# Blocks that end without GpSimd's drain, two sort passes with one block boundary less, and layer zero's order, basis and weights made inside its own block

### What does this kernel compute?

```python
edge_index = jnp.stack([src, dst])            # row = src, col = dst in layers 0 and 3
h = jnp.maximum(_layernorm(x, axis=-1), 0.0)
x = x + _L0_gnn_ref(h, edge_index, edge_attr_2, L0_gnn_weight)   # out[row] += sum_k t[e,k] * (h[col] @ w[k]), t = hat(attr0) x hat(attr1), 16 terms
h = jnp.maximum(_layernorm(x, axis=-1), 0.0)
x = x + _L1_gnn_ref(h, edge_index, ...)       # MLP on nodes, MLP on h[src], summed by dst, MLP, tanh
h = jnp.maximum(_layernorm(x, axis=-1), 0.0)
x = x + _L2_gnn_ref(h, edge_index, edge_type_8, ...)  # two relational layers, mean by dst and type
h = jnp.maximum(_layernorm(x, axis=-1), 0.0)
x = x + _L3_gnn_ref(h, edge_weight, src, dst) # four times: y[row] = sum of w * y[col]
```

### What was edited?

1. `Phase.block()` opens its blocks with `no_gpsimd_drain=True`. A block then ends in the same barrier, but GpSimd's sequencer doesn't drain ahead of it. In the built program GpSimd's drains go from 29 to 5 (of which the branch that this input doesn't take holds some). The five are one at the start and the four in `recycle`, whose block is opened by itself and keeps its drain.
2. `reload_phase` is gone. The high `sort_pass` begins with the same DMA and the same three VectorE instructions, in its own block.
3. The pieces of the first normalization move by one place: piece 0 lies in turn 0, and piece 7 behind the turns, where before piece 0 lay ahead of them.
4. `order_phase`, `basis_phase` and "pad0" become parts of layer zero's block. `order_part` makes `a_gather` first, straight from the loaded records, and GpSimd's gathers wait for that alone (`ready=gathered`). TensorE waits for `wpad`, once, ahead of its first transposition. The hat functions lie in `msgs` instead of tiles of their own, and ScalarE's last step is cut in two.
5. "order_b" comes behind `carry_part` and ahead of `fold_part`. Its records are loaded into the room of `basis`, so SyncE waits for the last scan before it, and everything SyncE issues later (the loads of `fold_part` among it) waits too.

```diff
     def block(self):
-        return self.ctx.enter_context(self.nc.Block())
+        return self.ctx.enter_context(self.nc.Block(no_gpsimd_drain=True))
...
         @block.vector
         def _(dve):
+            if reload is not None:
+                dve.wait_ge(loaded, 16)
+                nc.vector.tensor_copy(ki[:], rec[:, :, 0]).then_inc(read, 1)
+                dve.wait_ge(read, 1)
+                nc.vector.tensor_scalar(ki[:], ki[:], LO_BITS, None, ALU.logical_shift_right).then_inc(read, 1)
+                dve.wait_ge(read, 2)
+                nc.vector.tensor_scalar(minus_digit[:], ki[:], -1.0, None, ALU.mult).then_inc(read, 1)
+                dve.wait_ge(read, 3)
...
-            if norm:
-                for step in norm.dve(dve, 0):
-                    step()
...
             turns(dve, rank_columns)
+            if norm:
+                for step in norm.dve(dve, TURNS):
+                    step()
...
+        if reload is not None:
+            @block.sync
+            def _(sp):
+                sp.dma_start(rec[:], reload.rearrange("(p j) w -> p j w", j=COLS)).then_inc(loaded, 16)
...
-    reload_phase(nc, s, "reload_" + n, rec, halfway)
-    sort_pass(nc, s, "high_" + n, rec, s["minus_hi"], s["base_hi"], HI, out, False, normed=normed)
+    sort_pass(nc, s, "high_" + n, rec, s["minus_hi"], s["base_hi"], HI, out, False, normed=normed, reload=halfway)
...
+def order_part(st, block, nc, s, name, table, o, payload, room, free=None):
...
+    @block.sync
+    def _(sp):
+        if free is not None:
+            free(sp)
+        sp.dma_start(rec, rows).then_inc(landed, 16)
+        sp.wait_ge(cleared, 2)
+        by_part(sp, before[1:P, :], rows[0:P - 1, COLS - 1, :], edges)
+        by_part(sp, after[0:P - 1, :], rows[1:P, 0, :], edges)
+
+    @block.vector
+    def _(dve):
+        nc.vector.memset(before[:], -1.0).then_inc(cleared, 1)
+        nc.vector.memset(after[:], -1.0).then_inc(cleared, 1)
+        c = Chain(dve, own)
+        dve.wait_ge(landed, 16)
+        nc.vector.tensor_copy(o["gather"][:, 0:COLS], rec[:, :, 1]).then_inc(gathered, 1)
...
+        dve.wait_ge(edges, 64)
...
+    return gathered
...
     @block.gpsimd
     def _(pool):
+        if ready is not None:
+            pool.wait_ge(ready, 1)
+            pool.sem_inc(tick, 1)
...
-        order_phase(nc, s, "order_a", sorted_src, by_src, [(weight[:], 2), (attr[:], (3, 5))])
-        order_phase(nc, s, "order_b", sorted_dst, by_dst, [(kind[:], 2)])
...
+                number_part(block, nc, room)
+                gathered = order_part(st, block, nc, s, "order_a", sorted_src, by_src, [(weight[:], 2), (attr[:], (3, 5))], room)
+                loaded = pad_part(st, block, nc, "pad0", [wpad[:]],
...
+                basis_part(st, block, nc, s, attr, basis, msgs[:, :, F], split_in(0), split_in(2 * BASIS))
...
+                    pe.wait_ge(*loaded)
...
+                scans, _ = message_part(st, block, nc, s, "msg0", tables["h0"], F, by_src, wpad, basis, BASIS * BASIS, F, msgs, banks, ready=gathered)
...
                 made = carry_part(st, block, nc, s, "carry0", by_src, scans, carry[:, 0:F], bank)
+                order_part(st, block, nc, s, "order_b", sorted_dst, by_dst, [(kind[:], 2)], room, lambda sp: scans.done(sp, TURNS))
                 taken = fold_part(st, block, nc, s, d, w, banks, scans)
```

More of the change, by code:

```diff
@@ L543, in zero_tables, with sort_pass @@
     sp.wait_ge(s["x_in"], 32)
-def sort_pass(nc, s, name, rec, minus_digit, base, buckets, out, first, aside=None, normed=None):
+def sort_pass(nc, s, name, rec, minus_digit, base, buckets, out, first, aside=None, normed=None, reload=None):
     NO, SHARE, NJ = 8, 4, 4
@@ L680, in _ @@
             mine = [k for k in range(BODY) if k % SHARE < SHARE - 1]
-            if norm:
-                for step in norm.act(act, 0):
-                    step()
+            if reload is not None:
+                act.wait_ge(read, 3)
             def columns(t, first_turn):
-                steps = dict(zip(ACT_AT, norm.act(act, t + 1))) if norm else {}
+                steps = dict(zip(ACT_AT, norm.act(act, t))) if norm else {}
                 def distance(n):
@@ L718, in _ @@
             turns(act, columns)
+            if norm:
+                for step in norm.act(act, TURNS):
+                    step()
+        if reload is not None:
+            @block.sync
+            def _(sp):
+                sp.dma_start(rec[:], reload.rearrange("(p j) w -> p j w", j=COLS)).then_inc(loaded, 16)
         if aside is not None:
@@ new lines, in sort_records, with __init__ @@
+    sort_pass(nc, s, "high_" + n, rec, s["minus_hi"], s["base_hi"], HI, out, False, normed=normed, reload=halfway)
+class OrderRoom:
+    def __init__(self, st, rec, flag_ps):
+        self.rec, self.flag_ps = rec, flag_ps
+        self.before, self.after = st.sb("before", [P, REC]), st.sb("after", [P, REC])
+        self.open = st.sb("open", [P, COLS])
+        self.length, self.no_end, self.row0 = st.sb("length", [P, 1]), st.sb("no_end", [P, 1]), st.sb("row0", [P, 1])
+        self.spare_i, self.spare = st.sb("spare_i", [P, COLS], i32), st.sb("spare", [P, COLS])
+        self.flag = st.sb("flag", [P, 2, F2])
+        self.numbered = st.sem("numbered")
@@ L1386, in _, with basis_part @@
                 act.wait_ge(stored[b], 32 * ((NP + 1 - b) // 2))
[L1389 removed]
+def basis_part(st, block, nc, s, attr, basis, place, hat, away):
     B = BASIS
[L1393 to L1425 removed]
@@ new lines, in basis_part, with _ @@
+    ph = Part(st, "hat")
+    shift = ph.sb("shift", [P, B])
+    place_i = ph.sb("place_i", [P, COLS], i32)
+    numbered, placed = ph.sem("numbered"), ph.sem("placed")
+    own, set_, far, near = ph.sem("own"), ph.sem("set"), ph.sem("far"), ph.sem("near")
+    @block.vector
+    def _(dve):
+        for u in range(B):
+            nc.vector.memset(shift[:, u:u + 1], 1.0 - u * 2.0 / (B - 1)).then_inc(set_, 1)
+        dve.wait_ge(numbered, 1)
+        nc.vector.tensor_copy(place, place_i[:]).then_inc(placed, 1)
+        dve.wait_ge(near, 2)
+        nc.vector.tensor_tensor(basis[:].rearrange("p e (u v) -> p e u v", v=B),
+                                hat[:, 0, :, :].unsqueeze(3).to_broadcast([P, COLS, B, B]),
+                                hat[:, 1, :, :].unsqueeze(2).to_broadcast([P, COLS, B, B]), ALU.mult).then_inc(own, 1)
+        dve.wait_ge(own, 1)
+        dve.wait_ge(placed, 1)
@@ new lines, in _ @@
+    @block.gpsimd
+    def _(pool):
+        nc.gpsimd.iota(place_i[:], pattern=[[1, COLS]], base=1, channel_multiplier=COLS).then_inc(numbered, 1)
+    @block.scalar
+    def _(act):
+        act.wait_ge(set_, B)
+        for a in range(2):
+            for u in range(B):
+                nc.scalar.activation(away[:, a, :, u], attr[:, :, a], ACT.Abs, bias=shift[:, u:u + 1]).then_inc(far, 1)
+        act.wait_ge(far, 2 * B)
+        for a in range(2):
+            nc.scalar.activation(hat[:, a, :, :], away[:, a, :, :], ACT.Relu, bias=s["ones"][:, 0:1],
+                                 scale=-(B - 1) / 2.0).then_inc(near, 1)
@@ L2681, in graph_kernel @@
             basis, wpad = sb("basis", [P, COLS, BASIS * BASIS], fp32, half), sb("wpad0", [P, 8, 256], fp32, half)
-            basis_phase(nc, s, attr, basis, msgs[:, :, F])
             flat_w = d["L0_gnn_weight"].rearrange("u v i o -> i (u v) o")
-            pad_phase(nc, "pad0", [wpad[:]],
-                      [(wpad[F * q:F * (q + 1), q, :].rearrange("p (k o) -> p k o", o=F), flat_w) for q in range(8)])
             with Phase(nc, "layer0") as st:
```

197 lines of the change are left out of this document (68 added, 129 removed).

### Where does the old version spend its time?

How to read it: one execution, slowest core, us unless ns; L and a number is a source line. 1 busy time by engine, 2 the same in 40 slices (tenths; PEclk the granted TensorE clock), 3 DMA queues, 4 the chain that set the end, 5 groups by cost and what they waited for, 6 DMA issues and landing times. The chain is left out here.

```text
span 10540.1 us, 51987 instructions
## 1 busy us (share of the span) xinstructions
PE 3731.3 (35%) x13686; PEld 1864.2 (18%) x13749; DVE 3339.3 (32%) x7179; ACT 1626.4 (15%) x3019; POOL 5959.5 (57%) x5982
## 2 busy tenths in 40 slices
PE   3433314311977775575992343320220000000000
PEld 1001113200433232232441232320110000000000
DVE  6665535412632232232444464320230000000000
ACT  4655400000432221111221000000110000000000
POOL 3556646774034425555222664677557676767775
PEclk8665557655988887787996676665665555555555
DMA  5000010001100000000002111110221111111101
GB/s 162 3 12 12 13 24 6 6 7 26 49 17 13 13 14 9 12 12 12 10 13 55 10 17 18 12 15 18 79 63 12 13 11 11 13 11 6 6 6 53
DMA packets 288668, 229.96 MB, mean 22 GB/s; under 512 B 174761, under 2 KB 260173, under 8 KB 283983
## 3 DMA queue, kind: packets, MB, share of 16 engines
q0 software_dynamic: 191360, 62.66, 6.8%
q1 hardware_dynamic: 95462, 156.50, 5.1%
q10 hardware_dynamic: 1548, 7.40, 0.2%
HBM read 112.75 MB, written 113.33 MB: 21 GB/s over the span
## 5 line engine op out<-in xcount | busy, mean ns | idle before, releaser
L2544 POOL DMA_INDIRECT prop_rows<-step,places x1176 | 1205.7, 1025 | 369.5 <-issue 362.2
L1691 PE MATMUL nmlp_mid_ps<-nmlp_hid,w_self 128*128 128x500 f32 x1600 | 769.4, 626 | 87.9 <-DVE nmlp_mid L1802 76.7
L1209 PE MATMUL steps_bank<-ident,msgs 128*16 128x128 f32 x4 | 1.5, 382 | 2201.9 <-remote 1104.1
L1948 POOL DMA_INDIRECT t_mlp<-emlp_res_rows,tile_write x392 | 406.4, 1037 | 657.1 <-DVE emlp_res_rows L2136 539.4
L742 POOL DMA_INDIRECT sorted_once<-low_a_data,low_a_place x392 | 383.1, 977 | 361.1 <-DVE low_a_place L655 246.0
L997 POOL DMA_INDIRECT layer_rows<-t_h,b_gather x392 | 376.0, 959 | 336.9 <-POOLq L86 144.2
L1605 POOL DMA_INDIRECT edge_rows<-t_h,tile_src x392 | 378.6, 966 | 285.3 <-DVE emlp_stack L1459 168.3
L1802 DVE TENSOR_SCALAR nmlp_mid<-nmlp_mid_ps,w_self_b 128x500 f32<-128x500 f32 x400 | 293.7, 738 | 735.2 <-PE nmlp_mid_ps L1691 408.6
L742 POOL DMA_INDIRECT sorted_src<-high_a_data,high_a_place x392 | 392.3, 1001 | 236.4 <-issue 114.1
L2565 DVE TENSOR_TENSOR msgs<-prop_rows,weight 128x128 f32<-128x128 f32 x196 | 57.9, 295 | 1472.8 <-DMA prop_rows<-step,places 948.4
L1273 POOL DMA_INDIRECT t_y<-msgs,a_write_i x392 | 426.7, 1088 | 120.0 <-issue 120.0
(11 more groups left out here) (420 smaller groups left out, 9350.2 us busy)
## 6 DMA issues: line engine op xcount, KB each, us to landing
prop_rows<-step,places POOLq DMA_INDIRECT x1176
t_agg<-zero SPq DMA_DIRECT2D x12, 1400.0 KB
nrel_sums<-t_agg SPq DMA_DIRECT2D x25, 672.0 KB
emlp_same<-same_flat SPq DMA_DIRECT2D x14, 896.0 KB
step<-msgs SPq DMA_DIRECT2D x18, 448.0 KB
t_mlp<-nmlp_res_rows POOLq DMA_DIRECT2D x25, 265.6 KB
sorted_once<-low_a_data,low_a_place POOLq DMA_INDIRECT x392
sorted_src<-high_a_data,high_a_place POOLq DMA_INDIRECT x392
```

The costliest lines, as they stand in the source:

```text
L1691: last = nc.tensor.matmul(mid_ps[:, h, 0:M], w["self"][:, j, h * P:(h + 1) * P], hid[:, u % 2, j, :], start=(j == 0), stop=(j == 1))
L1948: pool.indirect_dma_start(out=out, out_offset=bass.IndirectOffsetOnAxis(ap=tiles[2][:, c * CHUNK + k:c * CHUNK + k + 1], axis=0), in_=res_ ...
L2544: pool.indirect_dma_start(out=rows[:, g, k * width:(k + 1) * width], out_offset=None, in_=table, in_offset=bass.IndirectOffsetOnAxis(ap=ga ...
```

### How fast was the old version?

| | us |
|---|---|
| median of 3 runs | 10529.95 (10526.13 to 10545.73) |
| the profiled execution, its device time | 10541.83 |
| its span from the first to the last instruction | 10540.1 |
| busy in it: POOL, PE, DVE, ACT | 5959.5, 3731.3, 3339.3, 1626.4 |

### What was predicted before the run?

GpSimd's indirect DMAs were taken to bound sort and layer zero, VectorE's chain layer zero's end. Terms −20 −25 +12 −0.5 −7.6 −9.2 −0.6 −10.3 = −61 us take 10530 to 10469, range 10437 to 10503.

### Faster or slower?

The edit saved 0.86% of the run time.

| | us |
|---|---|
| before, median of 6 runs | 10517.16 (10495.47 to 10545.73) |
| changed, median of 6 runs | 10421.34 (10397.71 to 10460.85) |
| ratio | 0.9914 (0.9886 to 0.9943) |

The change makes the kernel 96 us faster by the medians, 60 to 120 by the interval. The six times of the changed kernel are spread over 63 us, and the profiled one is the slowest of them. That is the key to the miss, as will be seen.

What follows compares the result with a forecast made beforehand.

Steps and rivals of the forecast that it cites:

- Drains: GpSimd's drains at block ends: fixed work, saving 8.5, 7.6, 9.2 and 10.3 us; 0 at sort's end and after layer2.
- The rival that the work is owed elsewhere: At removed drains: GpSimd's next DMA or `recycle`'s barrier pays instead, −24 us fall away, giving 10493; chance 0.11.
- Between the passes: Between the sort passes: drain, block boundary and piece 0 gone, second pass 20.5 us earlier, taken as −20.
- Sort to gather: From the sort to layer zero's first gather: the gather waits only for order_a's records and one cast, −53.4 us.
- The port: Gathers beside order_a: VectorE copies in two-port mode lock GpSimd out of descriptor writing, estimated under 1 us.
- the 4 that I had put down for another reason: Layer zero's gathers: VectorE meets its first message later, so GpSimd's first long wait grows by about 4 us.
- Layer zero in this profile: Layer zero: chain's end −25 us from −49 (last scan), +35 (order_b) and −11 (tail), plus +12 for its drain.
- order_b took 41.8 us: Layer zero, VectorE's chain between carry and fold: order_b moved there costs +35 us, bounds +8 and 50.
- The tail behind it: Layer zero, VectorE's chain from the split on: now behind GpSimd's last scatter, its 30.71 us wait a third shorter, −11.
- the exposed drain: Layer zero's end: GpSimd's drain, formerly beside VectorE's counts, now stands in `recycle` behind the barrier, +12 us.
- the lower bound of −43: Layer zero's chain end: the bound on the gain side, beside the estimate of −25 and the other bound of −10.
- The step that failed is the first one: Layer zero's end: VectorE's chain behind the last scan sets it, with GpSimd having 39 us to spare.

Runs made afterwards that it cites:

- e2: Kernel before, with blocks ending without GpSimd's drain and nothing else changed: ratio 0.9963, −38 us.
- e7: Changed kernel with VectorE's basis product cut into eight pieces: ratio 0.9921 to the kernel before.
- e5: Kernel before, unaltered, timed and profiled again as a control: ratio to itself 1.0002.
- e1: Changed kernel, unaltered, timed and profiled again: ratio 0.9912 to the kernel before.
- e6: Changed kernel with order_b's VectorE work put ahead of the wait for the fold's products, its transpositions behind the fold's matmuls: ratio 0.9921 to the kernel before.
- e10: Changed kernel with one GpSimd wait ahead of layer zero's scatter 0, until 170 message banks are summed: ratio 0.9901 to the kernel before.
- e14: Kernel before with one GpSimd wait ahead of layer zero's scatter 0, until 170 message banks are summed: ratio 0.9989.
- e8: Kernel before with only the sort's part (reload inside the second pass, normalization pieces moved), drains as before: ratio 0.9995, −5 us.
- e3: Changed kernel with the blocks' drains restored, so the moved work alone: ratio 0.9935 to the kernel before, −67 us.
- e9: Changed kernel with three GpSimd waits, ahead of layer zero's scatters 0, 16 and 32: ratio 0.9923 to the kernel before.
- e11: Kernel before with three GpSimd waits, ahead of layer zero's scatters 0, 16 and 32: ratio 1.0008.

### Why the prediction missed

**Drains: right where they went, wrong in that they are of a fixed size.** −8.5 (e2), −7.9 and −8.9 us at three ends were forecast as −8.5, −7.6 and −9.2. The rival that the work is owed elsewhere fell with e2. But the four in `recycle` took 5.95, 8.63, 13.5 and 14.5 us. The first is less than the 8.545 at the same place before, a gain that I put at 0. The third, behind layer two's scatters, was 8.62 before, a loss of 4.9 us that I put at 0 too. The rows, before and changed:

```profile
L86 POOLq DRAIN  x1: 8622/8622/8622, 7544.0 to 7544.0; - x1
L115 POOLq DRAIN  x1: 13545/13545/13545, 7467.5 to 7467.5; - x1
```

At this place the drain took 8.62 or 8.63 us in all six profiles whose train of scatters had a wait of 22 to 32 us in it, 10.3 in e7, whose wait was 14, and 12.4 to 14.3 in the six without such a wait. So here its length goes with the stall, and a part of what a stall costs comes back in the drain. What sets it elsewhere stays open: behind layer zero's scatters, which had no wait in either profile, it was 12.4 us in before and 8.6 in e5. The Trainium skill, page "VectorE: DVE Perf Modes", section "The DRAIN you can't avoid", gives 12 ns for the drains that stand at a program's start and end. That doesn't describe these drains of GpSimd at the ends of blocks: the measurements decide.

**Between the passes: right**, 18.2 for 20. What the 2 us are was not tested; one instruction of piece 0 (1.81 us) stands among the first ranks.

**Sort to gather: right**, −54.6 for −53.4.

**The port: wrong.** The rule that I weighed and set at under 1 us cost 6.4 (7.38 against 0.95). I had looked for copies; the instruction that held GpSimd is a product of two SBUF inputs. The Trainium skill's page "SBUF — State Buffer", section "Who interferes with whom", says that a VectorE instruction with two SBUF inputs contends with a GpSimd one that reads SBUF. The trace agrees: the gather, which reads its offsets there, ended 0.8 us behind the product. The same section infers that such a product doesn't stall a gather's descriptors; the measurement decides against that. It cost little in the sum: the gathers' train took 563.8 us for 560.0, +3.8, which is the 4 that I had put down for another reason and no more than trains differ from profile to profile (562.2 in e5, 561.0 in e1).

**Layer zero in this profile: the right sum from terms that were off.** From its first gather to the next block it grew by 40.1 us, where the terms of the forecast give 40.4. That is partly luck. The last scan came 12.9 us later (918.9 to 931.8), not 4, so that against the sort's end it moved by −41.7 and not −49. order_b took 41.8 us instead of 35. Of this 18.7 came back ahead of `w_msg`, 14.9 of them in the fold's wait, which I had not expected, so that its net price there is 23 us (94.0 to 117.1 from the carry to `w_msg`). The tail behind it gave 4.0, where I had put 11. And the exposed drain cost 8 us (from VectorE's last instruction to the next block, 1.6 to 9.7), where I had put 12. In the working, the lower bound of −43 doesn't come out of its terms either: −49 + 15 − 11 is −45.

**The step that failed is the first one**: "VectorE's chain behind the last scan (2367.29) sets that end, and GpSimd has 39 us to spare." It is true of the profiled execution and not of the kernel. In the profile at hand the places give what was forecast, within 8 us: −18.2 −54.6 +40.1 (layer zero to the next block, 1134 to 1174, forecast +40.4) −7.9 −8.9 +5.8 (layer two's end) −9.4 (the steps' end, 25.9 to 16.5) = −53 for −61. In the other case, which e5 and e7 show, the next block is at 1113 before and after. There order_b and VectorE's later last instruction (1092 against 1079) lie in GpSimd's shadow. Its drain of 8.6 us is exposed in both kernels. So the 40 us are not paid, and the same places give −93. Six runs of the changed kernel fall into 10398 to 10411 (three), 10432, and 10455 to 10461 (two): the cases stand 61 us apart after the change (1113 and 1174) and 21 before (1113 and 1134). So by these places the change is worth 93 us where both kernels are in the early case, 53 where both are in the late one, and the measured 96 lies at the first. How often each case comes was not counted; the times of single runs don't tell it surely (e6's profile is of the early case at 10432), and the interval of 60 to 120 holds mixtures too. Equal treatment (e10 against e14) gives −93 without that question.

**What decides the case** is shown by the timelines. In before, the last pause in the gathers and VectorE's message products behind it:

```profile
1980.83 0.95 POOL L997 DMA_INDIRECT msg_rows<-t_h,a_gather  x1 [4.89 <-remote]
...
1992.90 0.66 DVE L1061 TENSOR_TENSOR msg_prod<-layer_banks,basis 128x512 f32<-128x512 f32 x1
...
1994.53 0.68 DVE L1061 TENSOR_TENSOR msg_prod<-layer_banks,basis 128x512 f32<-128x512 f32 x1
...
1996.40 0.67 DVE L1061 TENSOR_TENSOR msg_prod<-layer_banks,basis 128x512 f32<-128x512 f32 x1
...
2001.44 0.69 DVE L1061 TENSOR_TENSOR msg_prod<-layer_banks,basis 128x512 f32<-128x512 f32 x1 [3.32 <-remote]
...
2010.57 0.69 DVE L1061 TENSOR_TENSOR msg_prod<-layer_banks,basis 128x512 f32<-128x512 f32 x1 [7.16 <-remote]
```

For some 16 us behind a pause of 4.9 the products follow each other in 1.6 or 1.9 us. Then, GpSimd issuing on, the steps grow to 5.0, 9.1 and 9.8 us and stay at 11.2, with 13 to 15 now and then, 11.8 on the mean. The pauses recur every 24 gathers, some 35 us, as GpSimd then waits until TensorE has freed a buffer. The scatters have no pause. If the last one lies ahead of gather 368, the fast stretch ends in the gathers, and 30 slow steps are left. If it lies ahead of 384, the fast stretch reaches into the scatters, and 23 are left, which begin some 17 us later. 7 × 11.8 − 17 is 66 of the 68 us. (In e8 it was 376, and the last scan 897.) Of the ten profiles without these waits six show 368 (last scan at 915 to 932) and three 384 (842 to 851). What sets the phase is open: before and e5 both paused first ahead of gather 80, and next ahead of 104 and 96. That one wait moves the last scan to 747 at phase 368 too (e14) shows that GpSimd's unbroken issuing is the cause; by which way it holds the others up stays open.

e3 (−67 for −32) fits this, since the 32 was read from late profiles. Layer two's stall comes on top: 22 to 32 us in five of six profiles of the old order, and of the new in one of eight (another had 14). It may have the same mechanism, which was not tested. It costs less than its length, since the drain behind it is shorter: the scatters and the way to the steps together took 728.4 us in before and 719.8 in the changed kernel, so the +5.8 above belongs together with −14.4 in the train, and with both the sum for the profiled pair is −67. In e8, of the old order and without the stall, the two took 729.2. In the changed order, without the blocks' drains, they took 719 to 721 with no stall or the short one, and 736.6 with it (e9), so it may hold up to some 17 us of the measured 96. Why the new order mostly escapes it stays open; the pair with a stall in both profiles, e9 and e11, still gives −88.

### What carries over to other kernels?

Ask of a stage with two nearly equal chains what the other one would give, and how far apart single runs lie: here a profile showed the end set by VectorE, as seven of the ten without the waits did, and in the other three GpSimd set it. Where an engine that issues without a break slows the answers of the rest, one short wait in it, placed where others lag, lets them catch up: in e14, 12.6 us of wait took 172 off the last scan. Then ask again which chain ends the stage. Here it was GpSimd, so the kernel gained only 12 of them (0 to 25). Remove a drain where nobody else works, and look at what stands next to a long two-input VectorE instruction.

### What was unexpected in the hardware?

- While GpSimd issues indirect DMAs every 1.25 to 1.4 us, results of TensorE reach VectorE at 11.2 us a bank, 11.8 on the mean; for 16 to 18 us behind a pause of about 5 us it is 1.6 to 1.9 us (before, rows above).
- A two-input VectorE product of 6.69 us made the gather begun beside it last 7.38 us; eight of 0.97 us made four of them last 1.46 to 1.71 (e7).
- GpSimd's drain behind trains of indirect DMAs took 6 to 14.6 us, with values that recur to the nanosecond (5952, 8545, 8632, 9193 ns). Behind layer two's scatters it was 8.6 us where GpSimd had waited 22 to 32 us within the train, and 12.4 to 14.3 where it had not. No place showed it paid elsewhere when it was left out.
